# Post-norm decoder with 160 experts: the last three turns of the pipelined front written as programs of their own, experts chosen on logits, home addresses added by TensorE

**Profile.** How to read it: one execution, slowest core, us unless ns; L and a number is a source line. 1 busy time by engine, 2 the same in 40 slices (tenths; PEclk the granted TensorE clock), 3 DMA queues, 4 the chain that set the end, 5 groups by cost and what they waited for, 6 DMA issues and landing times.

```text
span 1227.5 us, 17257 instructions
## 1 busy us (share of the span) xinstructions
PE 970.5 (79%) x4838; PEld 807.0 (66%) x4838; DVE 829.0 (68%) x1420; ACT 636.2 (52%) x1541; POOL 766.2 (62%) x676
## 2 busy tenths in 40 slices
PE   6598797979969969969967967530788888889576
PEld 5477676868858858858856856420677777778455
DVE  0669888798997997998999984434344444444266
ACT  5666675764854854854854532210355555556300
POOL 0444656556677876876878873756477777777500
PEclk9798999999989989979988989875899999999898
DMA  7383814834024124123023010214799888998597
GB/s 234 137 266 103 262 56 139 273 99 129 15 76 143 40 84 134 43 87 130 33 88 131 29 59 33 84 60 165 223 284 299 268 277 255 287 288 259 184 365 248
DMA packets 118458, 195.45 MB, mean 159 GB/s; under 512 B 17684, under 2 KB 83378, under 8 KB 115922
## 3 DMA queue, kind: packets, MB, share of 16 engines
q1 hardware_dynamic: 79890, 134.54, 34.5%
q0 software_dynamic: 16512, 35.19, 7.8%
q10 hardware_dynamic: 21952, 24.51, 6.3%
HBM read 155.21 MB, written 75.64 MB: 188 GB/s over the span
## 4 chain that ended last, share of the span: by engine, by line
PE 52%; DVE 16%; DMA 12%; issue 8%; POOL 7%; ACT 3%; SPq 2%; DVEq 0%; POOLq 0%; ACTq 0%
PE Y L834 11%; DMA inf_all<-xe_dram 8%; PE DA L1535 5%; DVE DA L1135 5%; PE DA L1542 4%; PE QF L940 4%; PE PB L807 4%; PE QF L947 4%; POOL xe_dram L458 4%; PE PB L798 4%; DMA inf_all<-acc_dram 2%; PE QA L846 2%; DVE hb_all L1142 2%; PE PB L824 1%; DVE stats L1161 1%
## 5 line engine op out<-in xcount | busy, mean ns | idle before, releaser
L405 POOL TENSOR_TENSOR inf_all<-bc_all,du 128x1024 f32<-128x1024 f32 x128 | 306.0, 2393 | 203.9 <-DVEq L1133 127.4
L1135 DVE TENSOR_TENSOR_SCAN DA<-DA,inf_all 128x1024 f32<-128x1024 f32 x128 | 293.3, 2291 | 23.3 <-ACT DA L590 20.4
L1504 POOL DMA_INDIRECT yp_dram<-u,sz x216 | 212.8, 985 | 86.2 <-issue 46.4
L834 PE MATMUL Y<-hb_all,ident 128*128 128x256 f32 x1024 | 247.4, 393 | 11.0 <-DVE u L1151 10.9
L834 PEld LDWEIGHTS Y<-hb_all,ident 128*128 128x128 f32 x1024 | 200.0, 198 | 46.8 <-DVE u L1151 15.1
L590 ACT ACTIVATE DA<-dl,a_neg 128x255 f32<-128x255 f32 x512 | 212.0, 462 | 0.2
L1535 PE MATMUL DA<-sz,hb_all 128*128 128x128 f32 x864 | 138.1, 283 | 37.2 <-DVE sz L1674 33.7
L1142 DVE TENSOR_TENSOR hb_all<-DA,bc_all 128x1024 f32<-128x1024 f32 x128 | 156.2, 1220 | 9.2 <-DVE DA L1135 0.5
L458 POOL DMA_INDIRECT xe_dram<-x2e,ad_i x128 | 133.6, 1044 | 38.9 <-issue 34.6
L1535 PEld LDWEIGHTS DA<-sz,hb_all 128*128 128x128 f32 x864 | 114.8, 193 | 47.8 <-DVE sz L1674 43.7
L1542 PE MATMUL DA<-hb_all,sz 128*128 128x256 f32 x432 | 130.8, 385 | 0.0
(11 more groups left out here) (297 smaller groups left out, 1551.7 us busy)
## 6 DMA issues: line engine op xcount, KB each, us to landing
hb_all<-in_w_moe SPq DMA_DIRECT2D x216, 256.0 KB
bc_all<-bc_dram SPq DMA_DIRECT2D x32, 1024.0 KB, 5.6
inf_all<-xe_dram SPq DMA_DIRECT2D x216, 140.0 KB
bc_all<-yp_dram SPq DMA_DIRECT2D x16, 1024.0 KB, 6.3
xe_dram<-zeros ACTq DMA_DIRECT2D x2, 7420.0 KB, 24.9
xe_dram<-zeros ACTq DMA_DIRECT2D x1, 7560.0 KB, 26.1
yp_dram<-u,sz POOLq DMA_INDIRECT x216
xt<-in_xT SPq DMA_DIRECT2D x8, 256.0 KB, 3.4
```

Source lines behind the costliest of these rows:

```text
L405: g.tensor_tensor(inf[(b * NTAU + t) % NI][:, :, :], bc[gr][:, 0, :, :], du[p][:, c, :].unsqueeze(1).to_broadcast([P, SG, T]), ALU.mult).t ...
L834: ins = mm(Y[:, 0:T], ident[:, :], hb[t % NH][:, n, :], start=gr == 0 and n == 0, stop=gr == NG - 1 and n == SG - 1, skip_group_check=True)
L1135: v.tensor_tensor_scan(da[:, :], da[:, :], inf[(b * NTAU + t) % NI][:, :, :].rearrange("p n t -> p (n t)"), 0.0, ALU.mult, ALU.add).then_i ...
L1504: g.indirect_dma_start(yp_dram, bass.IndirectOffsetOnAxis(ap=pid[:, half * UNROLL + s_:half * UNROLL + s_ + 1], axis=0), ys[s_][:, :], Non ...
```

**Timings so far.**

| | before |
|---|---|
| median of 3 runs, us | 1233.62 (1232.79 to 1239.9) |
| span of the profiled execution, us | 1227.5 |
| PE busy, us | 970.5 (79%) |
| DVE busy, us | 829.0 (68%) |
| ACT busy, us | 636.2 (52%) |
| POOL busy, us | 766.2 (62%) |

**Computes.**

```python
# x: 8 batches x 256 tokens x 256; everything in float32
u, z = split(x @ in_proj.T); u = silu(causal_conv4(u))         # Mamba: inner 512, 16 states
dt, Bm, Cm = split(u @ x_proj.T); delta = softplus(dt @ dt_w.T + dt_b)
h = h * exp(delta * A) + delta * u * Bm; y = sum(h * Cm)        # scan over 256 steps
x = layernorm(x + ((y + u * D) * silu(z)) @ out_proj.T)
q = x @ Wq + bq; k, v = ctx @ Wk + bk, ctx @ Wv + bv           # attention over ctx, one head
r = layernorm(x + 2 * ctx + softmax(q k / 16) v @ Wo + bo) * g1 + b1_
r = layernorm(r + relu(r @ W1 + b1) @ W2 + b2) * g2 + b2_      # hidden 1024
x = layernorm(x + r)
p = sigmoid(x @ router.T + bias)                                # 160 experts
w, idx = top_k(p, 8); w = 2.5 * w / (sum(w) + 1e-9)
out = layernorm(x + sum_k w_k * down[idx_k](silu(gate[idx_k] x)) + shared(x))
```

**Patch.** The drain turns 8 to 10 are replaced by a program for each engine (`tail`), which lists the work of batches 5, 6 and 7 in an order of its own. Batch 7 is handled in halves of 128 tokens, in PSUM halves of its own, so output projection, attention and both matmuls of its feed-forward layer need not share a bank with batch 6. Its projection is accumulated chunk by chunk. Roots of the norms in the tail are taken by ScalarE's Sqrt and a VectorE reciprocal, where before GpSimd raised to a power, ScalarE normalised and GpSimd scaled; scaling and offset are folded in VectorE's operations. The 48 scatters of the last three batches stand back to back in GpSimd's program.

Experts are chosen on the logits; the exponential is taken of the 16 chosen values of a partition and no longer of all 320. For batches 5 to 7, TensorE adds the home address and 2^18 times the mask to the ranks, so that a maximum finds the chosen addresses without the two VectorE operations before. The counts of all batches come out of the last ranking itself. In the last real turn some work is left out of the common turn (the shared expert of batch 5) and stands in the tail.

```diff
+        L5, L6, L7 = NB - 3, NB - 2, NB - 1
+        DA0 = [DA[0][:, 0:512], DA[0][:, 512:1024]]
+        DA1 = [DA[1][:, 0:512], DA[1][:, 512:1024]]
+        A7 = DA0
+        H6 = [PB, QA]
+        RAW = {L5: QF, L6: PB, L7: PB}
+        HOMED = {L5: DA1[1], L6: QA, L7: QA}
+        lifted = sz[0][:, 2, 0:P // 2].bitcast(BF16)
+        EARLY = {3: 3, 4: 4, 6: 6, 7: 7, 8: 8, 9: 9, 10: 10, 11: 11, 12: 12, 13: 13, 14: 14}
+
+        def step(q, k):
+            return QT * k + q + 1
...
+            def last_scatter(b, c):
+                if c == 0:
+                    pool.wait_ge(addr_d.sem, addr_d.at(b, 1))
+                    pool.sem_inc(tick, 1)
+                q, k = c // TOPK, c % TOPK
+                g.indirect_dma_start(xe_dram, bass.IndirectOffsetOnAxis(ap=ad_of[b][:, q, k:k + 1], axis=0),
+                                     rows_of[b][:, q, :].bitcast(I32), None).then_inc(scat.sem, 16)
+
...
+            def tail():
+                base2_(L6)
+                last_twice()
+                for c in range(NSOON, QT * TOPK):
+                    scatter(NB - 4, 0, c)
+                settle(NB - 4)
+                last_base_x1()
+                last_x1_offset()
+                for c in range(QT * TOPK):
+                    last_scatter(L5, c)
+                    if c == 9:
+                        last_base2()
+                for c in range(QT * TOPK):
+                    last_scatter(L6, c)
+                for c in range(QT * TOPK):
+                    last_scatter(L7, c)
+
...
-            def router(b):
-                act.wait_ge(lg_c.sem, lg_c.at(b, 1))
-                s.activation(key[:, :, :], key[:, :, :], ACT.Exp, scale=-1.0).then_inc(lg_e.sem, 1)
+            def chosen_exp(b):
+                act.wait_ge(pick.sem, pick.at(b, 2))
+                s.activation(pr[:, :, :], top[:, :, :], ACT.Exp, scale=-1.0).then_inc(lg_e.sem, 1)
 
...
+            def last_eps():
+                s.activation(eps_l, zeros[:, 0:1], ACT.Copy, bias=LN_EPS).then_inc(k_tap.sem, 1)
+                s.activation(lifted, ident[:, :], ACT.Copy, scale=float(LIFT)).then_inc(k_tap.sem, 1)
+                act.wait_ge(k_tap.sem, 4)
+
+            def root0(q):
+                act.wait_ge(stat1[0].sem, stat1[0].at(L7, step(q, 2)))
+                s.activation(rs_l[:, q:q + 1], mv_l[:, q, 1:2], ACT.Sqrt, bias=eps_l).then_inc(root_d[0].sem, 1)
+
...
+            def tail():
+                chosen_exp(L5)
+                last_eps()
+                ffn1_6(0)
+                root0(0)
+                root0(1)
+                last_shared(L5)
+                x1T7_out(0)
+                ffn1_6(1)
+                x1T7_out(1)
+                q7_out(0)
+                q7_out(1)
+                softmax7(0)
+                softmax7(1)
+                pT7_out(0)
+                pT7_out(1)
+                ffn1_6(2)
+                root1(0)
+                root1(1)
+                ffn1_6(3)
+                x2aT7_out(0)
+                x2aT7_out(1)
+                ffn1_7(0, 0)
+                root2(L6, 0)
+                root2(L6, 1)
+                ffn1_7(0, 1)
+                root3(L6, 0)
+                root3(L6, 1)
+                ffn1_7(1, 0)
+                x2T6_out()
+                ffn1_7(1, 1)
+                chosen_exp(L6)
+                root2(L7, 0)
+                root3(L7, 0)
+                last_shared(L6)
+                root2(L7, 1)
+                x2T7_out(0)
+                root3(L7, 1)
+                x2T7_out(1)
+                chosen_exp(L7)
+                last_shared(L7)
+
+            for s_ in range(FIRST_TURN, NB):
                 turn(s_, s_ % 2)
+            tail()
 
         def front_tensor(pe):
             mm, tr = nc.tensor.matmul, nc.tensor.transpose
...
+            def crowded_rank(b):
+                raw, homed = RAW[b], HOMED[b]
+                total = raw[:, QT * NE:(QT + 1) * NE]
+                if b == L5:
+                    pe.wait_ge(lg_c.sem, lg_c.at(L5, 1))
+                    pe.wait_ge(outflow_d.sem, outflow_d.at(L7, NTAU))
+                    pe.wait_ge(k_tap.sem, 4)
+                elif b == L6:
+                    pe.wait_ge(stat1[2].sem, stat1[2].at(L6, step23(L6, 1, 0)))
+                    pe.wait_ge(x2T_c.sem, x2T_c.at(L6, 1))
+                else:
+                    pe.wait_ge(cum_c.sem, cum_c.at(L6, 1))
+                mm(homed[:, 0:NE], ident[:, :], home[:, :], start=True, stop=False)
+                pe.wait_ge(mask_d.sem, mask_d.at(b, 1))
+                pe.wait_ge(msum_d.sem, msum_d.at(b, 1))
+                mm(total, ones[:, :], msk_b[:, 0, :], start=True, stop=False)
+                mm(total, ones[:, :], msk_b[:, 1, :], start=False, stop=False)
+                mm(total, ones[:, :], m_sum[:, :], start=False, stop=True)
+                for q in range(QT):
+                    at = slice(q * NE, (q + 1) * NE)
+                    mm(raw[:, at], earlier[:, :], msk_b[:, q, :], start=True, stop=False)
+                    for r in range(q):
+                        mm(raw[:, at], ones[:, :], msk_b[:, r, :], start=False, stop=False)
+                    ins = mm(raw[:, at], ones[:, :], m_sum[:, :], start=False, stop=True)
+                ins.then_inc(cnt_f.sem, 1)
+                for q in range(QT):
+                    at = slice(q * NE, (q + 1) * NE)
+                    if q > 0:
+                        mm(homed[:, at], ident[:, :], home[:, :], start=True, stop=False)
+                    mm(homed[:, at], lifted, msk_b[:, q, :], start=False, stop=False)
+                    for r in range(q):
+                        mm(homed[:, at], ones[:, :], msk_b[:, r, :], start=False, stop=False)
+                    mm(homed[:, at], earlier[:, :], msk_b[:, q, :], start=False, stop=False)
+                    ins = mm(homed[:, at], ones[:, :], m_sum[:, :], start=False, stop=True)
                 ins.then_inc(cum_f.sem, 1)
...
+            def out7(c):
+                if c == 0:
+                    pe.wait_ge(outflow_d.sem, outflow_d.at(L7, NTAU - 1))
+                pe.wait_ge(y_d.sem, y_d.at(L7, c + 1))
+                for q in range(QT):
+                    ins = mm(A7[q][:, 0:D], u[1][:, c, rows_half(q)], w_out[:, c, :], start=c == 0, stop=c == NC - 1, skip_group_check=True)
+                    if c == NC - 1:
+                        ins.then_inc(out_f.sem, 1)
+
...
+            def ffn1_7(q, h):
+                pe.wait_ge(x2aT_c.sem, x2aT_c.at(L7, q + 1))
+                if q == 0:
+                    pe.wait_ge(cum_c.sem, cum_c.at(L5, 1))
+                else:
+                    pe.wait_ge(h_c.sem, h_c.at(L7, h + 1))
+                for i in range(4):
+                    c = 4 * h + i
+                    for k in range(KD):
+                        ins = mm(DA1[h][:, i * P:(i + 1) * P], w_1[:, k, c * P:(c + 1) * P], x2aT_7[:, k, rows_half(q)], start=k == 0, stop=k == KD - 1)
+                ins.then_inc(h_f.sem, 1)
+
...
+            def tail():
+                sum_(L7, 14)
+                x2aT6()
+                out7(0)
+                sum_(L7, 15)
+                out7(1)
+                ffn1_6(0)
+                out7(2)
+                out7(3)
+                ffn1_6(1)
+                last_shared(L5, fT)
+                x1T7(0)
+                crowded_rank(L5)
+                x1T7(1)
+                q7(0)
+                q7(1)
+                scores7(0)
+                scores7(1)
+                pT7(0)
+                ffn1_6(2)
+                pT7(1)
+                merge7(0)
+                merge7(1)
+                ffn1_6(3)
+                last_shared_out(L5)
+                ffn2_6(0)
+                x2aT7(0)
+                x2aT7(1)
+                ffn2_6(1)
+                ffn1_7(0, 0)
+                ffn1_7(0, 1)
+                ffn1_7(1, 0)
+                ffn1_7(1, 1)
+                x2T6()
+                last_router(L6, 0)
+                last_router(L6, 1)
+                crowded_rank(L6)
+                last_shared(L6, fT)
+                ffn2_7(0)
+                ffn2_7(1)
+                last_shared_out(L6)
+                x2T7(0)
+                last_router(L7, 0)
+                x2T7(1)
+                last_shared(L7, x2T_7)
+                last_router(L7, 1)
+                crowded_rank(L7)
+                last_shared_out(L7)
+
...
-            def choose(b):
-                dve.wait_ge(lg_e.sem, lg_e.at(b, 1))
-
-                v.tensor_scalar(key[:, :, :], key[:, :, :], -1.0, -1.0, ALU.mult, ALU.add).then_inc(key_d.sem, 1)
-                dve.wait_ge(key_d.sem, key_d.at(b, 1))
+            def choose(b, lg):
+                dve.wait_ge(lg_c.sem, lg_c.at(b, 1))
                 dve.sem_inc(tick, 1)
                 for q in range(QT):
-                    v.max(top[:, q, :], key[:, q, :]).then_inc(pick.sem, 1)
+                    v.max(top[:, q, :], lg[:, q, :]).then_inc(pick.sem, 1)
                 for q in range(QT):
```

(206 more changed lines are left out.)

330 lines of the change are left out of this document (252 added, 78 removed).

**Effect.** Change in run time: -2.6%.

The changed kernel takes 1205.85 us (median of 4 runs, 1204.78 to 1208.35) against 1233.58 us: ratio 0.974, interval 0.9694 to 0.9787. The forecast was 1210 us.

The account below looks back on a forecast made before the run. The prediction took one chain of dependent steps in the drain, with no engine full, as the bound; 19 + 2 + 2 = 23 us (chain, scatters, turns 0 to 7) off 1233.6 gave 1210 us, range 1198 to 1226.

Parts of the forecast that it names:

- The mechanism: Drain, no engine full: batch 7's chain of dependent steps, then its scatters, shortens; the expert stage keeps its work, starts earlier.
- The chain: Drain, batch 7's last gated product to its addresses: 98.8 us comes to about 80 us, 19 us less.
- Batch 7 waiting behind batch 6: Drain: batch 7's norm and transposes stood behind batch 6's, whose ranking held its feed-forward until 782.60; 10 us less.
- Projection in chunks: Batch 7's output projection: three of four chunks done before the last gated product, 3 us less.
- Norms: Drain: GpSimd's roots and affine steps in four norms fall away, 8 us less.
- The feed-forward layer of batch 7: Drain: its 20.2 us now share TensorE with batch 6's second layer but overlap its norms; counted even.
- Choice and addresses: Drain: fewer VectorE steps in the addresses and the choice of experts, 3 us less.
- Table loads: Drain: ScalarE alternates Sqrt with Exp or Tanh; some four loads of 1.28 us on the chain, 5 us lost.
- The scatters: End of drain: 48 scatters no longer wait for whole turns and the 2.40 us gap falls away, 2 us less.
- Turns 0 to 7: Turns before the drain: they lose a mask step and the wait for a wide exponential, 2 us less in all.

**Why the prediction was right, and where its terms were not.**

**The mechanism held.** It said that the drain of the last batches, one chain of dependent steps with no engine full, would get shorter, and that the expert stage would only start earlier. The first held; whether the expert stage kept its length is open, as said below. The forecast was 1210 us (1198 to 1226); measured were 1205.85 us, 27.7 us less than before. That the sum, 23 us, came so near is partly luck: the chain gave 13 us more than forecast, the first turns 4.6 less and the stage behind the scatters 4.5 less. From batch 7's last gated product to its addresses the chain fell from 98.8 to 66.6 us, and the last scatter ended 32.2 us earlier. That is the cause of the measured gain. It is made of several parts of similar size, and none alone carries it: with batch 7's feed-forward layer put back behind batch 6's router and ranking in the changed kernel (the old order) the chain took 74.9 us, still 23.9 us less than before.

**The chain: 19 us forecast, 32.2 us measured.** This is the mis-sized term. Cut at TensorE's rows the 32.2 us are 8.3 for the order of batches 6 and 7, 9.0 for the last two norms of both batches (3.9 and 5.1), 2.4 for batch 6's router and ranking, 5.0 for batch 7's feed-forward layer and 7.5 for its choice and addresses, the cost of the table loads already in them. The terms of the forecast one by one:

- *Batch 7 waiting behind batch 6, 10 us forecast.* Batch 7's transposes started 48.9 us after the last product before, and 23.1 us after it now. The order alone is worth 8.3 us (74.9 against 66.6), 1.9 of them in batch 6's transposes and logits, which ran at a lower granted clock behind a wait of 7.14 us. Another 6.3 us (48.9 to 42.6 us with the old order) is that batch 6's own norms, router and ranking, which batch 7 waited for, got shorter: 11.0 to 7.1 us for its last two norms, 11.3 to 8.8 us for router and ranking. If the four norms that the prediction priced are the last two of each batch, its 8 us cover 3.9 of this; batch 6's router and ranking had no term.
- *Projection in chunks, 3 us forecast.* Batch 7's projection ended 5.3 us after the last gated product before (738.98) and 3.3 us after it now (739.52), 2 us sooner. With the old order batch 6's second layer, behind which batch 7 stood, ended 26.7 us after that product, and 26.6 before, so there the chain had nothing of it. No run put the old projection back alone.
- *Norms, 8 us forecast.* The last two of batch 7 went from 11.0 to 5.9 us, 3.5 of it by the shorter norms (7.5 us in the kernel before with short norms and idle matmuls) and the rest in the tail, where only the second half of the batch stands behind the last matmul. Put alone into the kernel before, the short norms gave nothing (chain 99.0 us) because TensorE's granted clock was 0.50 in the feed-forward layer behind them; with 22 idle matmuls in the gaps the clock held 1.00 and the chain was 91.2 us, 7.6 less than before. By the rows the norms are worth 7.1 us of it, 3.5 for batch 6 and 3.5 for batch 7, as forecast in size, and the clock in batch 6's router and ranking 1.6, against a later start of 1.0. In the changed kernel the layer ran at 1.00 with batch 7's matmuls in batch 6's gaps. The prediction had no word for the clock.
- *The feed-forward layer of batch 7, counted as even.* With the old order it took 15.2 us in place of 20.2: before, TensorE waited 0.69 us and four times 0.93 us for ScalarE inside the layer, and now 0.26 us once, since the groups write two PSUM halves in turn and the tokens come in halves. With one half for all groups in the changed kernel three of the four waited 1.39 us for ScalarE and the chain grew by 4.1 us, to 70.7. In the changed kernel the layer takes 25.2 us, shared with batch 6, and those 10 us more are the price of starting it 19.5 us earlier (42.6 to 23.1).
- *Choice and addresses, 3 us forecast.* From the last transposes to the addresses 18.7 us became 11.2 with the old order (12.4 in the changed kernel, partly at a granted clock of 0.72). The logits as such are little of it: chosen on logits, the kernel before kept its chain, 99.0 us, with 0.8 us less in this part and as much lost before it, since the wide exponential lay behind a wait of 1.63 us for the shared expert. With the home addresses back on VectorE the chain was 2.0 us longer (68.6 against 66.6), 0.7 of them at a lower granted clock of TensorE. The largest piece shows in the rows: from the end of the logits' matmuls to the maximum that chooses it took 2.96 us before (818.12 to 821.08) and 0.15 us now (794.34 to 794.49). Choosing before the shared expert's step, straight from PSUM with the bias added by TensorE, was not run by itself.
- *Table loads, 5 us against.* They cost 2.0 us: with the roots left out, so that ScalarE's table never changed, the chain was 64.6 us. Half of it is the load before a tanh that stood between batch 7's halves, half comes with the lower clock behind it (0.72 in place of 1.00 from 790 to 795 us). The page ScalarE: Activation LUTs of the Trainium skill, section "What ACT_TABLE_LOAD costs", has about 1283 ns for a load and 1380 ns of drain behind it for every switch. The load agrees (1.28 us); here the next activation began 0.02 us behind the load (784.48 + 1.28, then 785.78), so no drain shows. And most loads ran while ScalarE had nothing to do: the one at 738.75 was over 0.73 us before its square root could start.

**The scatters: 2 us forecast, 2.6 measured** (26.5 to 23.9 us, the wait of 2.40 us for batch 6's rows to land gone; the other gap, 3.33 us, stayed as 3.46). It does not need the new order of scatters: in the kernel before with the short norms alone they also took 23.8 us, because GpSimd, free of batch 7's roots, began batch 6's scatters at 789.36 us and not at 813.20:

```profile
789.36 0.98 POOL L461 DMA_INDIRECT xe_dram<-x2e,ad_i  x1 [10.96 <-DVE ad_i L1355]
...
833.21 0.96 POOL L461 DMA_INDIRECT xe_dram<-x2e,ad_i  x1 [23.89 <-DVE ad_i L1355]
```

The prediction read the 26.5 us as 15 steps of 1.27 us and gaps of 2.40 and 3.33 us, which add up to 24.8; the rest is batch 6's last scatter, which ran until 833.37, and the last one's own time.

**Turns 0 to 7: 2 us less forecast, 2.6 us more measured.** The step that failed. Up to the start of turn 7 the scans stood where they had, within 0.3 us, so the steps taken out of turns 0 to 6 gave nothing. The mask step gave 1.7 us at the start of turn 7, of which 0.8 were left when VectorE's conversion of the addresses met two GpSimd operations and lost 3.6 us, as told below. Every one of the six executions that choose on logits had this stall, the kernel before with the choice on logits alone among them (3.84 us). But one of the four without that change, the kernel before with short norms and 22 idle matmuls, had it too, with the mask step in place. So the stall goes with the change, but its cause is not shown. The end of these turns moves by as much from execution to execution: the last gated product ended between 733.0 and 735.7 us in the four and between 733.7 and 736.7 in the six.

**32.2 us earlier, 27.7 us less.** Behind the last scatter ten executions took 367.7 to 380.1 us. The 4.5 us lie inside that spread. But the five with the drain of the kernel before took 367.7 to 377.5 us, 371.0 on average, and the five with the new tail 372.7 to 380.1, 376.8 on average; so the part behind the scatters may have got longer by the missing 4.5 us. These runs do not decide it.

**What to carry to other kernels.**

In the drain of a pipeline, find the chain through all batches that are still in flight: the steps of the batch ahead are on it as long as the last one waits for its bank or stands behind it in a program. Shortening steps and filling the gaps belong together: the short norms alone gave 0 us, since TensorE's clock had gone to half, and together with idle matmuls 7.6. Before counting a removed step, look at what the same engine waits for next: taking out the wide exponential saved 0.5 us for a batch and not 2, because VectorE waited for a tanh behind it anyway.

**What the runs showed of the hardware that was not expected.**

- **A small conversion that takes 3.8 us.** Timeline of DVE and POOL of the changed kernel in turn 7:

```profile
680.66 3.81 DVE L1706 CAST ad_i<-ad_f 128x16 int32<-128x16 f32 x1
680.76 5.85 DVE L1568 TENSOR_TENSOR_SCAN DA<-DA,inf_all 128x1024 f32<-128x1024 f32 x1
681.10 2.35 POOL L449 TENSOR_TENSOR inf_all<-bc_all,du 128x1024 f32<-128x1024 f32 x1
683.41 1.03 POOL L469 TENSOR_TENSOR x2a<-x2a 128x512 f32<-128x512 f32 x1
```

The conversion of 128x16 numbers takes 0.17 us elsewhere. Here it ended at 684.47 us, when GpSimd's two operations on SBUF ended (683.41 + 1.03 = 684.44). In the kernel before the same conversion took 0.17 us, and the row of GpSimd's operation began 0.47 us behind it, not 0.44:

```profile
681.68 0.17 DVE L1305 CAST ad_i<-ad_f 128x16 int32<-128x16 f32 x1
682.15 2.35 POOL L405 TENSOR_TENSOR inf_all<-bc_all,du 128x1024 f32<-128x1024 f32 x1
```

In all ten executions GpSimd's row begins 0.43 to 0.47 us behind the conversion's: the three at 0.46 or 0.47 us had no stall, the seven at 0.43 to 0.45 us had 3.81 to 3.84 us. In the kernel before, a scaling of 128x320 at the start of turn 7, one of the mask steps that the change removes, took 2.25 us in place of 0.32 and ended 0.2 us after a GpSimd operation:

```profile
652.30 2.25 DVE L1225 TENSOR_SCALAR key<-key 128x320 f32<-128x320 f32 x1
653.09 1.26 POOL L442 TENSOR_TENSOR base<-x2a,rows 128x512 f32<-128x512 f32 x1
```

With that step gone, the next one of VectorE, the mask's comparison, took 1.05 us in place of 0.33 and ended 0.2 us after the same GpSimd operation. The page SBUF — State Buffer of the Trainium skill, section "Who interferes with whom", says that casts and tensor_scalar can run in a mode that takes the port pair shared with GpSimd, and that the later of the two then waits for the whole instruction of the other. The rows agree in that VectorE's operation ended with GpSimd's; which was issued first they do not settle, as the stalled conversion's row begins before GpSimd's. A step of 0.17 us cost 3.6 us more in seven executions and nothing in three, with a difference of some hundredths of a microsecond in the rows; that this difference decides is not shown.
- **The clock fell when the chain got shorter.** The granted clock in batch 7's feed-forward layer, 780 to 795 us, was 1.00 in the kernel before, 0.50 with the short norms and also with 11 idle matmuls ahead of it, and 1.00 with 22. In the first of these TensorE stood still for 9.3 us up to 771.3 us, longer than in any of the others, and yet had the full clock in that stretch; which of the gaps decides is not known from these runs.
